# Clearing the edge counts beside the ranking, a fused ranking, and source products shared with ScalarE in a graph network kernel

### Which function is being tuned?

```python
# x: (1250, 512); src, dst, edge_type: (20000,); noise: (1250, 1)
h = relu(layernorm(x))
cond = silu(emb(noise) @ f_w1 + f_b1) @ f_w2 + f_b2
for i in range(4):
    y = cond_layer_norm(h, cond, ...)
    scores = einsum('ehd,ehd->eh', q[src], k[dst])        # q, k, v from y
    attn = softmax of scores over the edges of each src
    h = h + segment_sum(attn[:, :, None] * v[dst], src) @ wo + bo
    y = cond_layer_norm(h, cond, ...)
    h = h + relu(y @ m_w1 + m_b1) @ m_w2 + m_b2
x = x + h
def rgcn(x):                                              # twice, relu between
    w = einsum('rb,bio->rio', att, basis)                 # 2 relations, 30 bases
    msg = sigmoid(x[col] @ gate_w[r]) * x[col] @ w[r]     # r: the edge's type
    return segment_sum(msg, row) + x @ root + bias
return x + rgcn(relu(layernorm(x)))
```

### What does the change do?

- Ranking: the broadcast add, the multiply and the strided reduction become 20 instructions that add and multiply one bucket each, in place in `cum`, and a tree of five adds.
- Group lookup: instead of a comparison of 98 x 20 on one partition and a reduction, behind the sort, each partition counts in the ranking how many ends lie at or below its number, and TensorE turns that column into a row.
- Clearing of `count`: GpSimd clears 16 planes as soon as the counts of each bucket are known, and ScalarE the other four. `mask`, `cum` and `ph` move to the memory of the sort's buffers, so that `count` is free.
- Sort: VectorE makes the first eight columns of `src_place`, ScalarE the other eight, one activation each.
- The silu product and the low part of the condition go from GpSimd to VectorE. ScalarE's `node_relu` is spread over the batches, and the stores of its result stand behind load 30 instead of 10.
- Relation loads: 23 instead of 25 in the sort, 52 instead of 50 in the counting.
- The wait on the stored adjacency is split into three (tiles 0 to 3 before `k_hi`, 4 to 7 before `k_lo`, 8 and 9 before `v_hi`).

```diff
         bucket = m("bucket", [128, EC])
-        mask = m("mask", [128, NB, EC], bf16)
-        cum = m("cum", [128, NB, EC])
-        rank = m("rank", [128, NB, EC])
-        ph = m("ph", [F2, N])
-        ph_int = m("ph_int", [F2, N])
         assert m.at <= COUNT_END
...
         edge16 = m("edge16", [128, 3, ECP], f16)
+        edge_src32 = m("edge_src32", [128, ECP])
         edge_src, edge_dst, edge_place = (edge16[:, i, :] for i in range(3))
...
         chunk_hot = [m(f"chunk_hot{i}", [128, SORT_BATCH, TC], f16) for i in range(2)]
+        RANK_END = m.at
         node_no = m("node_no", [128, SW], f16)
-        group_no = m("group_no", [1, NG])
+        part_no = m("part_no", [128, 1])
+        reached = m("reached", [128, NB])
+        group_col = m("group_col", [128, 1])
         freq_off = m("freq_off", [F2, 4])
...
         m = Map(PLACE_AT)
-        group_ge = m("group_ge", [1, NG, NB])
+        ph = m("ph", [F2, N])
+        ph_int = m("ph_int", [F2, N])
+        mask = m("mask", [128, NB, EC], bf16)
+        cum = m("cum", [128, NB, EC])
+        assert m.at <= RANK_END
         m = Map(W_OUT)
...
         SORT_BATCHES = -(-EC // SORT_BATCH)
+        COUNT_POOL = 16
         LOADS_FIRST = NBG
-        LOADS_SORT = [2 + b % 2 for b in range(SORT_BATCHES)]
-        LOADS_COUNT = [50 * (n + 1) // NG - 50 * n // NG for n in range(NG)]
+        LOADS_SORT = [2 + (b % 3 == 2) for b in range(SORT_BATCHES)]
+        LOADS_COUNT = [52 * (n + 1) // NG - 52 * n // NG for n in range(NG)]
         ROWS = ((0, 112), (112, T))
...
                 load_bases(n)
-                if n == 2 * NBG:
+                if n == 6 * NBG:
                     for p in range(NP):
...
                 for r0, r1 in ROWS:
-                    sp.dma_start(adj[r0:r1, k, :], count[r0:r1, k, 0:N]).then_inc(adj_stored, 16)
+                    sp.dma_start(adj[r0:r1, k, :], count[r0:r1, k, 0:N]).then_inc(adj_stored[t // 4], 16)
                 sp.wait_ge(sbias_ready, t + 1)
...
                       allow_small_or_imprecise_dtypes=True).then_inc(consts, 1)
-            pool.iota(group_no[:], [[1, NG]], base=0, channel_multiplier=0,
+            pool.iota(part_no[:], [[0, 1]], base=0, channel_multiplier=1,
                       allow_small_or_imprecise_dtypes=True).then_inc(consts, 1)
...
 
-            def silu():
-
-                pool.wait_ge(z1_exp, 4)
-                pool.tensor_tensor(z1[:], z1[:], z2[:], ALU.mult).then_inc(silu_done, 1)
-
-            def cond_low():
-
-                pool.wait_ge(count_zero, 1)
-                pool.wait_ge(cond_hi, 1)
-                pool.tensor_tensor(cond3[32:32 + C, :], z2[:], cond3[0:C, :].bitcast(fp32), ALU.subtract).then_inc(cond_ready, 1)
-
             node_phases()
             attention_blocks()
+            pool.wait_ge(own_ready, 2)
+            pool.memset(count[:, 0:COUNT_POOL, :].bitcast(fp32), 0.0).then_inc(count_zero, 1)
             node_scales()
-            silu()
-            pool.wait_ge(pos_ready, 1)
-            pool.wait_ge(z1_ps, 1)
-            pool.memset(count[:].bitcast(fp32), 0.0).then_inc(count_zero, 1)
-            cond_low()
-            pool.wait_ge(cond_ready, 1)
 
...
             pe.matmul(PS[:, 4, NB:2 * NB], ones_b[:], own[:], start=True, stop=True).then_inc(prefix_ps, 1)
+            pe.wait_ge(own_ready, 2)
+            pe.transpose(PS[0:1, 7, 0:NG], group_col[0:NG, :], ident[0:NG, 0:NG]).then_inc(prefix_ps, 1)
             pe.wait_ge(fw_in, 16 * 9)
...
                 pe.wait_ge(sort_hot, b + 1)
+                pe.wait_ge(sort_src, b + 1)
                 cols = min(SORT_BATCH, EC - SORT_BATCH * b)
...
 
-            def node_relu():
-
-                act.wait_ge(x_scaled, 1)
-                for p in range(NP):
-                    for a in range(2):
-                        i = 2 * p + a
-                        h = act.activation(x0[p][:, a, :], x0[p][:, a, :], ACT.Relu, bias=xnmr[0:T, i:i + 1],
-                                           scale=xrstd[0:T, i:i + 1])
-                    h.then_inc(h0_ready, 1)
+            def node_relu(p):
+
+                if p == 0:
+                    act.wait_ge(x_scaled, 1)
+                for a in range(2):
+                    i = 2 * p + a
+                    h = act.activation(x0[p][:, a, :], x0[p][:, a, :], ACT.Relu, bias=xnmr[0:T, i:i + 1],
+                                       scale=xrstd[0:T, i:i + 1])
+                h.then_inc(h0_ready, 1)
+
+            def source_places(b):
+
+                if b >= 2:
+                    act.wait_ge(sort_used, b - 1)
+                act.wait_ge(place_done, b + 1)
+                for i in range(SORT_BATCH // 2, SORT_BATCH):
+                    c = SORT_BATCH * b + i
+                    h = act.activation(src_place[b % 2][:, :, i], place_hot[:, :, i], ACT.Copy, scale=edge_src32[:, c:c + 1])
+                h.then_inc(sort_src, 1)
 
...
             store_weights(0)
-            node_relu()
+            source_places(0)
+            act.wait_ge(node_no_ready, 1)
+            for k in range(COUNT_POOL, NB, 2):
+                z = act.activation(count[:, k:k + 2, :].rearrange("p k s -> p (k s)").bitcast(fp32), node_no[0:T, :], ACT.Copy, scale=0.0)
+            z.then_inc(count_zero, 1)
             loads_done = [LOADS_FIRST, 1]
...
             for b in range(7):
+                source_places(b + 1)
+                if b < NP:
+                    node_relu(b)
                 loads_follow(LOADS_SORT[b])
...
             for b in range(7, SORT_BATCHES):
+                if b + 1 < SORT_BATCHES:
+                    source_places(b + 1)
                 loads_follow(LOADS_SORT[b])
...
                 act.wait_ge(w_stored[i], 16 * (NW // 4))
-            act.wait_ge(adj_stored, 32 * NT)
 
...
                 def value_high(p, a):
+                    if lay == 0 and p == 0 and a == 0:
+                        act.wait_ge(adj_stored[2], 32 * (NT - 8))
                     if lay == 0 and p == 2 and a == 0:
...
                     cols = slice(W * p, W * (p + 1))
+                    if lay == p == 0:
+                        act.wait_ge(adj_stored[0], 32 * 4)
                     for c in range(4):
...
             v.memset(edge16[:, :, EC:ECP], 0.0)
+            v.memset(edge_src32[:, EC:ECP], 0.0)
+            v.tensor_scalar(edge_src32[:, 0:EC], src_i[:], 1.0, None, ALU.add)
             v.tensor_scalar(edge_src[:, 0:EC], src_i[:], 1.0, None, ALU.add)
...
 
-            v.scalar_tensor_tensor(edge_dst[:, 0:EC], tile_f[:], -float(T), dst_f[:], ALU.mult, ALU.add)
+            link(v.scalar_tensor_tensor(edge_dst[:, 0:EC], tile_f[:], -float(T), dst_f[:], ALU.mult, ALU.add))
 
...
             link(v.tensor_tensor_scan(ends[:], grp[:], grp[:], 0.0, ALU.add, ALU.max))
-            link(v.tensor_tensor(base[:], ends[:], grp[:], ALU.subtract))
+            v.tensor_tensor(base[:], ends[:], grp[:], ALU.subtract)
+            link(v.tensor_scalar(reached[:], ends[:], part_no[:, 0:1], None, ALU.is_le))
+            v.tensor_reduce(group_col[:], reached[:], AX.X, ALU.add).then_inc(own_ready, 1)
             link(v.scalar_tensor_tensor(base[:], base[:], float(GE), cum_before[:], ALU.mult, ALU.subtract))
             link(v.scalar_tensor_tensor(base[:], PS[:, 4, 0:NB], -1.0, base[:], ALU.add, ALU.add))
-            link(v.tensor_tensor(rank[:], cum[:], base[:].unsqueeze(2).to_broadcast([128, NB, EC]), ALU.add))
-            link(v.tensor_tensor(rank[:], rank[:], mask[:], ALU.mult))
-            link(v.tensor_reduce(pos[:], rank[:].rearrange("p k c -> p c k"), AX.X, ALU.add))
+            for k in range(NB):
+                last = v.scalar_tensor_tensor(cum[:, k, :], cum[:, k, :], base[:, k:k + 1], mask[:, k, :], ALU.add, ALU.mult)
+            link(last)
+            for k, n in ((10, 10), (5, 5), (2, 2), (1, 1)):
+                link(v.tensor_tensor(cum[:, 0:n, :], cum[:, 0:n, :], cum[:, k:k + n, :], ALU.add))
+            link(v.tensor_tensor(pos[:], cum[:, 0, :], cum[:, 4, :], ALU.add))
             link(v.tensor_scalar(pos_c[:], pos[:], 1.0 / 128, 1.0 / 256 - 0.5, ALU.mult, ALU.add))
...
             link(v.scalar_tensor_tensor(edge_place[:, 0:EC], pos_c[:], -128.0, pos[:], ALU.mult, ALU.add))
+            v.wait_ge(prefix_ps, 2)
+            v.tensor_scalar(group_tile[:], PS[0:1, 7, 0:NG], NB - 1.0, None, ALU.min)
             v.tensor_reduce(large[:], grp[0:1, :], AX.X, ALU.max).then_inc(pos_ready, 1)
 
-            v.wait_ge(x_sums, 2 * NT + 1)
             for b in range(SORT_BATCHES):
...
                     v.wait_ge(sort_hot, b)
+                else:
+                    v.wait_ge(z1_ps, 1)
+                    v.wait_ge(x_sums, 2 * NT + 1)
+                if b:
+                    v.wait_ge(sort_src, b)
                 v.tensor_tensor(place_hot[:], by_slot(edge_place), slot_no[:], ALU.is_equal)\
...
                 v.wait_ge(place_done, b + 1)
-                v.tensor_tensor(src_place[b % 2][:], place_hot[:], by_slot(edge_src), ALU.mult)
```

(31 more changed lines are left out.)

### What did one profiled run look like?

One profiled execution on the slowest core, in us unless ns is written; L12 is line 12 of the kernel. 1 busy time (PEld: TensorE's weight loads), 2 busy tenths in 40 slices (PEclk: granted clock), 3 DMA queues, 4 the chain that ended last, 5 costly groups with the idle time before them and its releaser, 6 DMA issues.

```text
span 2338.1 us, 36473 instructions
## 1 busy us (share of the span) xinstructions
PE 2201.4 (94%) x13797; PEld 1902.8 (81%) x13797; DVE 1594.8 (68%) x3323; ACT 1119.3 (48%) x1806; POOL 546.4 (23%) x401
## 2 busy tenths in 40 slices
PE   3889979999999999999999999999999999999998
PEld 1455658899888889988888998898899888877877
DVE  9989995478776558777656887763787774344233
ACT  5156652377733347763335775233677533231321
POOL 6000000166500026640004663000566200000000
PEclk9999979999999999999999999999999999999999
DMA  8887963111032011013102003111110421062034
GB/s 254 258 258 237 275 207 96 53 33 34 17 101 73 11 52 44 23 37 116 37 20 65 23 23 102 61 37 31 44 44 1 134 73 29 1 121 41 1 70 105
DMA packets 137379, 189.59 MB, mean 81 GB/s; under 512 B 61285, under 2 KB 61733, under 8 KB 137211
## 3 DMA queue, kind: packets, MB, share of 16 engines
q1 hardware_dynamic: 133208, 180.48, 27.8%
q10 hardware_dynamic: 4003, 6.79, 0.9%
HBM read 155.16 MB, written 32.07 MB: 80 GB/s over the span
## 4 chain that ended last, share of the span: by engine, by line
PE 75%; DVE 13%; ACT 5%; issue 5%; DVEq 1%; POOL 0%; SPq 0%; DMA 0%; ACTq 0%; POOLq 0%
PE PS L1045 10%; PE PS L1073 9%; PE PS L952 6%; PE PS L954 6%; PE PS L953 6%; PE PS L1059 6%; PE PS L938 5%; PE PS L942 4%; PE PS L939 4%; PE PS L1201 4%; PE PS L1211 4%; PE PS L859 4%; DVE chunk_hot L1675 2%; PE PS L812 1%; ACT prob L1434 1%
## 5 line engine op out<-in xcount | busy, mean ns | idle before, releaser
L793 POOL TENSOR_SCALAR prob<-prob,inv_den 125x1000 f32<-125x1000 f32 x160 | 444.4, 2777 | 0.0
L781 POOL TENSOR_TENSOR rstd<-var_eps,neg_half 125x2 f32<-125x2 f32 x45 | 35.5, 788 | 903.3 <-DVE var_eps L1597 903.3
L1434 ACT ACTIVATE prob<-prob,neg_max 125x1254 f32<-125x1254 f32 x160 | 215.5, 1347 | 56.8 <-DVE neg_max L1938 56.6
L1933 DVE CUSTOM_DVE_ANT_0 prob<-PS,sbias 125x1254 f32<-125x1254 f32 x160 | 233.0, 1456 | 11.5 <-issue 8.9
L1073 PE MATMUL PS<-pT_hi,v_hi 125*128 125x250 f32 x800 | 236.0, 295 | 0.0
L1952 DVE TENSOR_TENSOR pT_lo<-PS,pT_hi 125x1000 fp32r<-125x1000 f32 x160 | 191.1, 1194 | 50.7 <-ACT pT_hi L1451 50.7
L1073 PE MATMUL PS<-pT_lo,v_hi 125*128 125x250 f32 x800 | 224.2, 280 | 0.0
L1073 PE MATMUL PS<-pT_hi,v_lo 125*128 125x250 f32 x800 | 222.4, 278 | 0.0
L1059 PE MATMUL PS<-ident,prob 125*125 125x125 f32 x1600 | 201.2, 273 | 5.6 <-DVE pT_lo L1955 5.5
L1059 PEld LDWEIGHTS PS<-ident,prob 125*125 125x125 f32 x1600 | 195.7, 188 | 12.5 <-issue 7.5
L1449 ACT ACTIVATE pT_hi<-PS 125x1000 fp32r<-125x1000 f32 x160 | 162.0, 1012 | 82.7 <-PE PS L1059 82.7
(11 more groups left out here) (330 smaller groups left out, 5571.2 us busy)
## 6 DMA issues: line engine op xcount, KB each, us to landing
basis_t<-in_L_gnn_basis_dram SPq DMA_DIRECT2D x320, 192.0 KB, 4.2
sbias<-score_bias SPq DMA_DIRECT2D x40, 548.6 KB
adj<-adj SPq DMA_DIRECT2D x20, 546.9 KB
w_lo_raw<-in_L_gnn_m_w_dram SPq DMA_DIRECT2D x8, 1024.0 KB, 7.0
score_bias<-biases SPq DMA_DIRECT2D x10, 548.6 KB
adj<-count SPq DMA_DIRECT2D x10, 546.9 KB
xc<-x_lat SPq DMA_DIRECT2D x12, 448.0 KB
x_first<-x_lat SPq DMA_DIRECT2D x10, 448.0 KB
```

The source lines that it names most:

```text
L793: pool.tensor_scalar(prob[u % 3][:, 0:SPLIT], prob[u % 3][:, 0:SPLIT], inv_den[0:T, u % 4:u % 4 + 1], None, ALU.mult)\
L1434: act.activation(prob[u % 3][:], prob[u % 3][:], ACT.Exp, bias=neg_max[0:T, u % 4:u % 4 + 1], accum_out=den[0:T, u % 4:u % 4 + 1]).then_in ...
L1933: v.tensor_tensor_reduce(prob[u % 3][:].rearrange("p (j s) -> p j s", j=3), PS[0:T, 0:3, 0:SB], sbias[p % 2][a][:].rearrange("p (j s) -> p ...
```

### What were the times without the change?

| what | value |
|---|---|
| measured time, median of 3 runs | 2337.94 us (2336.54 to 2338.82) |
| the profiled execution's own time, its span | 2339.98 us, 2338.1 us |
| busy: TensorE, VectorE, ScalarE, GpSimd | 94%, 68%, 48%, 23% |
| chain of waits of the whole span | PE 75%, DVE 13%, ACT 5%, issue 5% |
| first one-hot of the sort, of the counting | 41.1 us, 126.2 us |
| last add of the counting | 309.4 us |
| stretch 126 to 310 us: VectorE busy, DMA share | 177.6 of 184 us, 0.77 |
| one `dst_place` of the sort beside a GpSimd product, else | 3.88 us, 1.22 us |

### What was predicted before the run?

VectorE was taken to set the pace in the first 126 us, before the counting can start. Terms summed to 26.5 us off and about 4 back, 22.5 us net: 2315.5 us, range 2308 to 2324.

### Faster or slower?

The edit hardly moved the run time (-0.32%).

The kernel took 2331.33 us (median of 18 runs, 2324.11 to 2334.32) against 2337.83 us for the kernel before on the same chips: ratio 0.9968, 95% interval [0.9961, 0.9975]. That is 6.5 us faster, outside the forecast range and less than a third of the 22.5 us that were forecast.

A forecast was written before the change was run, and what follows sets the result against it.

The forecast's parts named there:

- half of the sort's source products: In the sort, VectorE no longer makes half of ten source products of 1.22 us each: 5.5 us off.
- unlikely rival: ScalarE's eight small products pace the sort, 1.1 us each, batch about 9 us; with late basis loads 2343 us; slower: 0.02.
- Ranking: VectorE's 12.8 us of ranking become about 8.6 us by fused instructions and an add tree; 3.5 us off.
- Clearing inside the ranking: GpSimd clears sixteen of twenty planes inside the ranking, so VectorE's sort is no longer stretched: 13 us off.
- Group lookup: The lookup, 2.18 us and a reduction of equal size, leaves VectorE's path before the counting: 4.5 us off.
- Adjacency wait: Splitting the wait on the stored adjacency, 8.47 us of ScalarE idleness, gives only about 1.5 us.
- Given back by loads and DMA: Two more relation loads in the counting (1 to 2 us) and DMA demand of a shorter sort (about 2 us): about 4 lost.

### Why was the forecast wrong?

**The main cause.** Giving half of the sort's source products to ScalarE, forecast as 5.5 us off, cost about 11 us. With all source products made by VectorE and everything else of the change kept, the kernel took 2318.5 us, ratio to before 0.9921 [0.9904, 0.9937]; with ScalarE's half, as the change has it, the ratio is 0.9968 [0.9961, 0.9975]. The difference of 0.0047 is 11 us. In the traces the counting starts at 107.3 us without ScalarE's share and at 116.8 us with it, and what lies behind is as long in both (2209.4 and 2208.7 us).

**The step that failed.** The forecast took what VectorE saves, half of ten products of 1.22 us, as a gain, and gave ScalarE's side no price; it named that side only as an unlikely rival, with 1.1 us for a product, about 9 us for a batch and 2343 us in all. That duration was right (a median of 1.05 us), but the products overlap: eight in a row took 4.6 to 5.0 us, and batches followed each other after 6.3 to 7.5 us, the tenth after 10.7 us. Three things were left out.

- The product's price: eight of ScalarE's products of 128 elements with a step of 32 bytes keep it busy for 4.6 to 5.0 us, while VectorE saves 0.53 us (1.22 less 0.69). With ScalarE's other work in these batches, a normalisation of 1.6 us and a weight store of 1 us, that is 6.5 us and more, where VectorE's own batch was to fall from 6.4 to 5.9 us. So the batches did not get shorter: the ninth one-hot of places starts at 95.8 us with sharing and at 94.5 us without.
- The order on ScalarE: its rows in the trace follow the program's order, and behind the eighth batch stood a weight store, which follows TensorE's loads (and waited 2.1 us for them in another execution), and 5.2 us of evacuations of the condition (nine copies out of PSUM). The products of the ninth batch came behind them. VectorE waited 4.7 us for them, and then 5.0 us more for TensorE, which still had the ninth batch, three relation loads and the tenth batch to do. With eight of the nine evacuations left out the counting started at 112.0 us, 4.8 us earlier than in the change's first trace, and the ratio became 0.9932 [0.9915, 0.9948]. That they would cost nothing behind the products is not shown, since they were left out and not moved.
- TensorE's wait: it idled for 5.4 us before the ninth batch, and the first 24 of the 32 products then ran at a granted clock of 0.54, nearly all at the lower level of 1.2 GHz. The 32 products took 4.5 us, against 2.9 us in the kernel without ScalarE's share, where TensorE had been busy before and the clock was 1.00. Executions differ in this too: in one that took 2333.95 us the sort's mean clock was 0.84 instead of 0.90, and the counting started at 120.8 us. That the clock alone makes them differ is not shown.

Cheaper products bring the time back, but not by the way forecast. With the product cut by slots, so that ScalarE reads and writes neighbouring elements and eight products take 2.45 us, the kernel took 2316.21 us, ratio 0.9908 [0.9891, 0.9924]: what was forecast for the change, and within the intervals no different from VectorE alone. Batches were 5.9 us apart as forecast, and the ninth place one-hot came at 90.7 us; the evacuations in front of the ninth batch's products on ScalarE, and TensorE's last batches, then held the counting until 108.1 us. Whether sharing at the cheaper price gains anything over VectorE alone can't be told from these runs. How much of the loss the price makes and how much the order can't be split exactly: they overlap, since either edit alone, cheaper products or no evacuations, took most of it away.

**The other terms were right in sum**, in part because their misses cancel. Without the 5.5 us the forecast would have been 17 us; the kernel without ScalarE's share gained 17.9 us (2336.42 to 2318.5 us).

- Ranking: 2.2 us instead of 3.5. The twenty fused instructions take 0.30 us each and not 0.24. The forecast called 0.24 us the add's rate, but that rate (3.43 us for 3140 columns) gives 0.17 us for 157 columns; 0.24 us is what single-source operations of that size took before. These small instructions do not run at the rate of the large add.
- Clearing inside the ranking: 13 us, right. With all products on VectorE the sort, from its first selection to its last product, fell from 76.9 to 65.1 us although it now holds the silu product of 1.4 us. Before, sixteen selections took 11.0 us beside the clearing, and the first of them alone 8.43 us, until the clearing ended at 58.4 us (second row below); the two-source product started inside the clearing took its usual 1.2 us (first row). After, with the clearing in the ranking, no selection is slow. The Trainium skill's page "SBUF — State Buffer", section "Who interferes with whom", has VectorE and GpSimd share a pair of ports that one instruction holds until it ends, taken by VectorE's fast single-source forms but not needed by a two-source product beside a GpSimd operation that only writes. The traces agree with it in these rows.
- Group lookup: 4.5 us, right (7.9 us before and 3.3 us after, from the last product of the sort to the counting's first one-hot, without ScalarE's share).
- Adjacency wait: 1.5 us forecast. From the first sums of the counts to the first tile of q it took 53.5 us before and 50.1 and 51.5 us in two executions after: 2 to 3.4 us.
- Given back by loads and DMA: 4 us forecast, nothing found. The counting lasts 184.4 us before and 184.2 us after, although the DMA share in it rose from 0.85 to 0.93, and leaving out three of four DMAs of the later basis loads left the ratio at 0.9964 [0.9951, 0.9976].

The two rows for the clearing, from VectorE's timeline of the kernel before:

```profile
48.91 1.21 DVE L1683 TENSOR_TENSOR dst_place<-place_hot,edge 128x2048 f16<-128x2048 f16 x1
50.05 8.43 DVE L1675 TENSOR_SCALAR chunk_hot<-chunk_no,pos_c 128x196 f16<-128x196 f16 x1
```

### What carries over to other kernels?

Work handed to an idle engine has a price on that engine and a place in its queue: take the price from a row of the same access pattern, and list what stands before it in program order, above all work that waits for a third engine. Average idle time says nothing of it: ScalarE was busy for 8.3 us of the 67 us from 50 us to the end of the sort before, and the one place where it was not free made VectorE wait for 4.7 us, where the whole share could save 5.3 us (ten times 0.53 us). A shared batch also needs its consumer's wait counted: TensorE, which idled for the slower half, came back at a lower clock here.

### What did the runs show of the hardware?

A ScalarE product of 128 half-precision elements, read and written at a step of 32 bytes, has a median duration of 1052 ns, the same with neighbouring elements 386 ns (80 products in each trace). The Trainium skill's page "SBUF — State Buffer", section "Door 1: The DMA port swizzle", speaks of lines of 16 bytes in which neighbouring accesses run at full rate while every step to a new line pays. The runs agree with its direction, 2.7 times in duration. Whether the reading or the writing pays for the step was not tested.

The change was traced in two executions, of 2327.22 and of 2333.95 us. TensorE's first product of the ninth batch in the first one, with the idle time before it:

```profile
106.58 0.35 PE L834 MATMUL PS<-chunk_hot,src_place 128*128 128x196 f16 x1 [5.36 <-ACT src_place L1275]
```

Its granted clock, in tables of stretches of the first trace and then of the second (columns: length, busy time of PE, PEld, which is TensorE's loading of weights, DVE, ACT, POOL, granted clock, DMA share, GB/s). The first row holds the first 24 of that batch's 32 products, the second the relation loads behind them, the third nearly the whole batch in the second trace:

```profile
106.60:110.20 3.60, 3.60 (x24) 3.60 (x25) 3.55 (x5) 2.35 (x5) 0.00 (x0) 0.54 0.63 184
111.10:113.70 2.60, 2.60 (x25) 0.56 (x22) 0.03 (x1) 2.31 (x5) 0.00 (x0) 1.00 0.09 16
```

```profile
109.70:114.90 5.20, 5.20 (x32) 5.03 (x32) 4.50 (x5) 3.94 (x8) 0.00 (x0) 0.50 0.52 151
```

After 5.4 and 4.2 us of idleness the engine worked at the lower of its two levels (1.2 and 2.4 GHz) through most or all of the batch. With the evacuations left out it idled 1.1 us there, and over the same batch (102.5 to 105.1 us) the granted clock was 1.00. The length of one idle stretch does not settle it: after 1.69 us of idleness the seventh batch ran at 1.00 in the first trace (89.5 to 92.4 us) and at 0.62 in the second (90.6 to 95.1 us), where it took 4.5 us instead of 2.9 us.
